# Eight packed dense experts instead of six, two token tiles behind the loop, a later second gate-up unit

### Which function is being tuned?

```python
probs = softmax(x @ gate_weight.T)                 # 32 experts
topv, topi = top_k(probs, 8); topv = topv / topv.sum()
active = topv * alpha >= 0.05                      # or the likeliest one, if none is active
combine[token, topi] = topv * active / sum(topv * active)
for w_gu, w_d, c_e in experts:                     # 2*96 x 256, 256 x 96
    g, u = split(x @ w_gu.T)
    acc = acc + (silu(g) * u) @ w_d.T * c_e[:, None]
```

### What does the change do?

Experts 24 to 31 become the dense ones, and 24 instead of 28 entries are left in the lists. Their 768 hidden columns are packed in three units of 256, so that a gate-up is 512 columns wide instead of 384 and a down contracts 128 instead of 96 rows. Two tiles run behind the loop, interleaved, and none in front. The second gate-up unit of the loop moves from slot 1 to slot 2, and its turn to between slots 2 and 3. The scaling of the early unit moves from GpSimd (4 operations) to ScalarE (48).

```diff
-ND = 6
-FIRST = 4
-ES = E - FIRST
+ND = 8
+DC = 2 * P
+ES = E - ND
...
+BEHIND = 2
...
-        BESIDE = NT - 2
+        BESIDE = NT - BEHIND - 1
         MIN_STEPS = BESIDE + 1
-        EARLY_UNITS, BEFORE_RANKS = NT, 10
+        EARLY_UNITS, BEFORE_RANKS = NT, 8
...
+        def behind(beside_tiles):
 
             for c in range(RING):
-                for f in beside_tiles.get(c, ()):
-                    f(DenseTile(-1))
+                for f in beside_tiles.get(c - 0.5, ()) + beside_tiles.get(c, ()):
+                    for j in range(BEHIND):
+                        f(BehindTile(j))
...
                 for c in range(RING):
+                    for f in beside.get(c - 0.5, ()):
+                        f(DenseTile(i + 1))
                     for lag, f in stages:
                         f(Block(i, RING + c - lag, word, RING - 1 + c - lag))
                     for f in beside.get(c, ()):
...
# TensorE
-            beside_tiles = {0: (dense_gate_up(1), dense_turn_h(0)), 1: (dense_down(0), dense_gate_up(2), dense_turn_h(1)),
-                            2: (dense_down(1), dense_turn_h(2)), 3: (dense_down(2),)}
-            in_front(beside_tiles)
+            beside_tiles = {0: (dense_gate_up(1), dense_turn_h(0)), 1: (dense_down(0), dense_turn_h(1)),
+                            2: (dense_down(1), dense_gate_up(2)), 2.5: (dense_turn_h(2),), 3: (dense_down(2),)}
...
# ScalarE
+            for t in range(NT):
+                for lo, hi, e in segments(0):
+                    ins = eng.activation(early_h[:, t, lo:hi], early_h[:, t, lo:hi], ACT.Copy, scale=cw[:, t, e:e + 1])
+                ins.then_inc(F.dense_pool, 1)
...
-            beside_tiles = {0: (dense_silu(1), dense_copy_h(0)), 1: (dense_silu(2), dense_copy_h(1)), 2: (dense_copy_h(2),)}
+            beside_tiles = {0: (dense_silu(1), dense_copy_h(0)), 1: (dense_copy_h(1),), 2: (dense_silu(2),), 2.5: (dense_copy_h(2),)}
...
# VectorE
-                    for e in range(2):
+                    for lo, hi, e in segments(p):
                         ins = eng.scalar_tensor_tensor(
-                            out=dense_h[:, p - 1, e, :], in0=dense_s[:, e, :],
...
+                            out=dense_h[:, d.ring, p - 1, lo:hi], in0=dense_s[:, d.ring, lo:hi],
...
-            beside_tiles = {0: (dense_hidden(1),), 1: (dense_hidden(2),), 3: (dense_add,)}
+            beside_tiles = {0: (dense_hidden(1),), 2: (dense_hidden(2),), 3: (dense_add,)}
...
# SyncE, before the second accumulator is read into xnT
+                if (i + 1) * U > NT - BEHIND:
+                    eng.wait_ge(F.dense_pe, BehindTile(BEHIND - 1).pe(4))
```

More of the change, by code:

```diff
@@ L104, in now, with build @@
         return self.base + self.n
-def build(nc, x, wa, wb, gate, wgu, wd, alpha, const, out):
+def build(nc, x, wa, wb, gate, wgu, wd, wdd, alpha, const, out):
     _, const_at = const_table()
@@ L141, in build @@
         wb_sb = sb("wb_sb", [P, 4, KC, D])
-        wd_sb = sb("wd_sb", [INTER, E * D])
+        wd_sb = sb("wd_sb", [P, E * D])
+        wd_dense = wd_sb[:, ES * D:ES * D + ND * INTER // P * D].rearrange("p (c n) -> p c n", n=D)
         alpha_sb = sb("alpha_sb", [P, 1])
@@ L180, in build @@
         cw = sb("cw", [P, NT, E])
-        early_h = sb("early_h", [P, NT, 2 * INTER])
+        early_h = sb("early_h", [P, NT, DC])
         experts_part = ctx
@@ L193, in build @@
         act = per_expert("act")
-        dense_g = sb("dense_g", [P, 2, 2, INTER])
-        dense_u = sb("dense_u", [P, 2, 2, INTER])
+        dense_g = sb("dense_g", [P, 2, DC])
+        dense_u = sb("dense_u", [P, 2, DC])
         two = sb("logit_prob", [P, 2 * NT * E])
@@ L231, in build @@
         hT = sb("hT", [INTER, 2, P])
-        dense_s = sb("dense_s", [P, 2, INTER])
-        dense_h = sb("dense_h", [P, 2, 2, INTER])
-        dense_hT = sb("dense_hT", [INTER, 3, 2 * P])
         yo = sb("yo", [P, RING, D])
+        pad_to_loaded = sb("pad_to_loaded", [P, 1280])
+        dense_s = sb("dense_s", [P, BEHIND, DC])
+        dense_h = sb("dense_h", [P, BEHIND, 2, DC])
+        dense_hT = sb("dense_hT", [P, BEHIND, 3, DC])
         ctx.close()
@@ L535, in __init__, with nth, pe, act @@
             def __init__(self, g):
-                self.g, self.turn, self.t = g, g + 1, NT - 1 if isinstance(g, int) and g < 0 else g
+                self.g, self.t, self.ring, self.banks = g, g, 0, (PDG, PDY, PH)
             def pe(self, n):
-                return EARLY_UNITS + 6 * self.turn + n
+                return EARLY_UNITS + 6 * self.g + n
             def act(self, n):
-                return EARLY_UNITS + 5 * self.turn + n
+                return EARLY_UNITS + 5 * self.g + n
             def dve(self, n):
-                return 3 * self.turn + n
-        def in_front(beside_tiles):
-            for c in range(RING):
-                for f in beside_tiles.get(c, ()):
-                    f(DenseTile(-1))
+                return 3 * self.g + n
+        class BehindTile:
+            def __init__(self, j):
+                self.g, self.t, self.j, self.ring = None, NT - BEHIND + j, j, j
+                self.banks = ((PDG, PDY, PH), (PGU[0], PGU[1], PX))[j]
+            def nth(self, n):
+                return BEHIND * (n - 1) + self.j + 1 if n > 0 else 0
+            def pe(self, n):
+                return EARLY_UNITS + 6 * (NT - BEHIND) + self.nth(n)
+            def act(self, n):
+                return EARLY_UNITS + 5 * (NT - BEHIND) + self.nth(n)
+            def dve(self, n):
+                return 3 * (NT - BEHIND) + self.nth(n)
+        def behind(beside_tiles):
+            for c in range(RING):
+                for f in beside_tiles.get(c - 0.5, ()) + beside_tiles.get(c, ()):
+                    for j in range(BEHIND):
+                        f(BehindTile(j))
+        def dense_cols(p):
+            return slice(ES * GU + p * 2 * DC, ES * GU + (p + 1) * 2 * DC)
+        def segments(p):
+            at = range(p * DC, (p + 1) * DC)
+            cuts = [at[0]] + [n for n in at[1:] if n % INTER == 0] + [at[-1] + 1]
+            return [(a - p * DC, b - p * DC, ES + a // INTER) for a, b in zip(cuts, cuts[1:])]
         def pipeline(eng, steps, stages, words=False, beside_tiles={}, written_out=False):
@@ L558, in pipeline @@
             for c in range(RING):
+                for f in beside_tiles.get(c - 0.5, ()):
+                    f(DenseTile(0))
                 for lag, f in stages:
@@ L618, in early_gate_up @@
                 for k in range(KC):
-                    ins = eng.matmul(ps[:, d.bank, 0:2 * GU], xnT[:, k, d.t * P:(d.t + 1) * P], wgu_sb[:, k, 0:2 * GU],
+                    ins = eng.matmul(ps[:, d.bank, :], xnT[:, k, d.t * P:(d.t + 1) * P], wgu_sb[:, k, dense_cols(0)],
                                      start=k == 0, stop=k == KC - 1)
@@ L667, in experts_tensor @@
             ins.then_inc(F.made, 1)
-            eng.wait_ge(s_wd, 16)
-            eng.wait_ge(F.dense_pool, EARLY_UNITS + NT // U)
+            eng.wait_ge(s_wd, 32)
+            eng.wait_ge(F.dense_pool, EARLY_UNITS + NT)
             def dense_gate_up(p):
@@ L675, in run @@
                     for k in range(KC):
-                        ins = eng.matmul(ps[:, PDG, 0:2 * GU], xnT[:, k, d.t * P:(d.t + 1) * P],
-                                         wgu_sb[:, k, p * 2 * GU:(p + 1) * 2 * GU], start=k == 0, stop=k == KC - 1)
+                        ins = eng.matmul(ps[:, d.banks[0], :], xnT[:, k, d.t * P:(d.t + 1) * P],
+                                         wgu_sb[:, k, dense_cols(p)], start=k == 0, stop=k == KC - 1)
                     ins.then_inc(F.dense_pe, 1)
@@ L682, in run @@
                 def run(d):
-                    turned = RING * d.g + p - 1
-                    wait_past(eng, F.hT, turned)
+                    if d.g is not None:
+                        wait_past(eng, F.hT, RING * d.g + p - 1)
                     if p > 0:
                         eng.wait_ge(F.dense_added, d.dve(p))
+                    wait_past(eng, F.dense_act, d.act((0, 2, 3)[p]) if p > 0 or d.g is None or d.g > 0 else 0)
                     for e in range(2):
-                        h = early_h[:, d.t, e * INTER:(e + 1) * INTER] if p == 0 else dense_h[:, p - 1, e, :]
-                        ins = eng.transpose(ps[0:INTER, PH, (1 + e) * P:(2 + e) * P], h, ident[:, :])
+                        h = early_h[:, d.t, e * P:(e + 1) * P] if p == 0 else dense_h[:, d.ring, p - 1, e * P:(e + 1) * P]
+                        ins = eng.transpose(ps[:, d.banks[2], (1 + e) * P:(2 + e) * P], h, ident[:, :])
                     ins.then_inc(F.dense_pe, 1)
@@ L694, in run @@
                 def run(d):
-                    eng.wait_ge(F.dense_act, d.act((2, 4, 5)[p]))
+                    eng.wait_ge(F.dense_act, d.act((2, 3, 5)[p]))
                     if p == 0:
@@ L698, in run @@
                     for e in range(2):
```

(74 more changed lines are left out.)

### What did one profiled run look like?

One profiled execution on the slowest core, in us unless ns is written; L12 is line 12 of the kernel. 1 busy time (PEld: TensorE's weight loads), 2 busy tenths in 40 slices (PEclk: granted clock), 3 DMA queues, 4 the chain that ended last, 5 costly groups with the idle time before them and its releaser, 6 DMA issues.

```text
span 1147.7 us, 24110 instructions
## 1 busy us (share of the span) xinstructions
PE 954.5 (83%) x6668; PEld 742.0 (65%) x6669; DVE 664.1 (58%) x2556; ACT 492.5 (43%) x1237; POOL 632.1 (55%) x724
## 2 busy tenths in 40 slices
PE   5879679999998437999999999998775899999970
PEld 4667447777775326777777777776744577777740
DVE  4365963333333277888888888885469533333333
ACT  2223333333333145677667667766233133333320
POOL 1012314888888644666666666665122168888871
PEclk9987789999999658999999999999587899999985
DMA  8970002555555540000000000000520035555557
GB/s 328 289 247 23 10 22 48 88 89 88 89 88 89 69 146 1 2 2 2 2 1 3 1 2 2 2 2 2 226 77 0 23 74 89 87 89 88 88 76 234
DMA packets 56767, 82.83 MB, mean 72 GB/s; under 512 B 9472, under 2 KB 51712, under 8 KB 56064
## 3 DMA queue, kind: packets, MB, share of 16 engines
q0 software_dynamic: 25344, 36.78, 19.5%
q1 hardware_dynamic: 30608, 43.14, 11.2%
q10 hardware_dynamic: 720, 1.65, 0.4%
HBM read 48.37 MB, written 33.18 MB: 71 GB/s over the span
## 4 chain that ended last, share of the span: by engine, by line
PE 25%; DVE 15%; DMA 12%; issue 8%; POOL 1%; SPq 1%; ACT 1%; DVEq 0%; POOLq 0%; ACTq 0%
DMA acc<-yo,sidx 9%; DVE ps L1542 4%; PE ps L1367 4%; PE ps L1337 3%; PE ps L1352 3%; PE ps L1296 2%; DMA wgu_sb<-wgu 2%; DVE top L1542 2%; DVE low1h L940 1%; PE ps L1300 1%; PE ps L1311 1%; PE ps L1305 1%; PE ps L676 1%; PE ps L619 1%; PE ps L699 1%
## 5 line engine op out<-in xcount | busy, mean ns | idle before, releaser
L1542 DVE CUSTOM_DVE_ANT_0 ps<-ps,cst 128x256 f32<-128x256 f32 x512 | 205.8, 450 | 50.4 <-PE ps L1337 48.8
L1073 POOL DMA_INDIRECT acc<-yo,sidx x132 | 209.2, 1585 | 46.1 <-issue 28.8
L1633 POOL TENSOR_SCALAR_AFFINE_SELECT expd<-expd 128x512 f32<-128x512 f32 x256 | 158.4, 637 | 104.0 <-ACT expd L1485 99.7
L1063 POOL DMA_INDIRECT xg<-table,gidx x132 | 130.2, 986 | 136.4 <-DVE gidx L979 84.6
L1485 ACT ACTIVATE expd<-ps 128x512 f32<-128x512 f32 x256 | 148.0, 603 | 75.1 <-PE ps L1352 74.2
L992 DVE COPY sidx<-idx 128x1 uint32 (+1 forms) x132 | 20.2, 153 | 191.9 <-DMA acc<-yo,sidx 191.9
L724 PE MATMUL ps<-wgu_sb,xgT 128*128 x528 | 113.9, 339 | 2.4 <-issue 0.9
L699 PE MATMUL ps<-wd_sb,dense_hT 96*128 96x256 f32 x384 | 101.0, 386 | 2.8 <-ACT dense_hT L785 2.8
L676 PE MATMUL ps<-wgu_sb,xnT 128*128 128x384 f32 x256 | 98.7, 509 | 0.5 <-DVE dense_h L1000 0.4
L742 PE MATMUL ps<-wd_sb,hT 96*128 x264 | 89.1, 421 | 2.8 <-issue 0.7
L724 PEld LDWEIGHTS ps<-wgu_sb,xgT 128*128 128x128 f32 x528 | 84.6, 194 | 9.3 <-issue 8.9
(11 more groups left out here) (226 smaller groups left out, 2033.5 us busy)
## 6 DMA issues: line engine op xcount, KB each, us to landing
wgu_sb<-wgu SPq DMA_DIRECT2D x2, 6144.0 KB, 18.7
acc<-zeros SPq DMA_DIRECT2D x4, 2176.0 KB, 28.7
expd<-acc SPq DMA_DIRECT2D x8, 512.0 KB, 6.5
xnT<-acc SPq DMA_DIRECT2D x16, 256.0 KB, 6.8
wd_sb<-wd SPq DMA_DIRECT2D x1, 3072.0 KB, 33.0
xg<-table,gidx POOLq DMA_INDIRECT x132, 2.9
acc<-yo,sidx POOLq DMA_INDIRECT x132, 3.8
x_res<-x SPq DMA_DIRECT2D x4, 512.0 KB, 10.3
```

What stands on the lines that cost most here:

```text
L1063: eng.indirect_dma_start(out=xg[:, b.u, :], out_offset=None, in_=table, in_offset=bass.IndirectOffsetOnAxis(ap=gidx[:, b.u:b.u + 1], axis=0))\
L1073: eng.indirect_dma_start(out=F.accs[b.u % NACC], out_offset=bass.IndirectOffsetOnAxis(ap=sidx[:, b.u:b.u + 1], axis=0), in_=yo[:, b.u, :], ...
L1542: eng.tensor_tensor_reduce(out=scores, in0=scores, in1=cc(f"mask{at.slot}"), scale=1.0, scalar=-BIG, op0=ALU.add, op1=ALU.max, accum_out=t ...
L1633: eng.affine_select(out=e, in_=e, compare_op=ALU.is_ge, fill=0.0, base=0, pattern=[[0, 4], [-sign, P]], channel_multiplier=sign).then_inc( ...
```

### How long did it take before?

| what | value |
|---|---|
| median of 3 runs | 1145.75 us (1144.93 to 1148.97) |
| the profiled execution, its time and its span | 1149.76 us, 1147.7 us |
| TensorE matmul busy | 954.5 us, 83% |
| VectorE, ScalarE, GpSimd busy | 58%, 43%, 55% |
| gathers and scatters of blocks, both layers | 132 each |
| scatter: GpSimd's time for one, issue to landing | 1585 ns, 3.8 us |

### What was predicted before the run?

It took TensorE, busy 59.03 of 60 us, to bound the expert loop, scatters pacing almost as tightly. Dearer steps +14 us a layer, less about 2 for an earlier start, gave +12 a layer, +24 in all: 1169 us, range 1143 to 1188.

### Did it help?

Change in run time: +3.8%.

The changed kernel takes 1190.32 us (median; 1188.55 to 1192.75) against 1147.36 us measured beside it for the kernel before: a ratio of 1.0375, 95% interval 1.0357 to 1.0393, or 43 us more. The forecast was 1169 us with a range of 1143 to 1188. One of the four executions of the kernel with the late turn (the last experiment) ran slow, 1641.56 us at a mean granted clock of 0.555 where the others had 0.93, and is left out of its time.

The account below looks back on a forecast made before the run.

Parts of the forecast that it names:

- The turn would follow its gate-up at once, and TensorE stand about 1.3 us a tile.: Expert loop, last unit: silu and products lie between gate-up and turn, so TensorE stands about 1.3 us.
- A step with a tile would take 14.3 us.: Expert loop: 12.4 + 0.97 + 1.3 - 0.4 = 14.3 us a step, 14 steps taking 200 us against 186.
- 1.3 less 0.4: TensorE's stall before the turn, 1.3 us, less 0.4 us a step of existing gather waits that may be swallowed.
- TensorE bounds the loop, so that wider gate-ups lengthen every step.: Expert loop: work or waits on TensorE lengthen a step; gate-ups of 1.93 instead of 1.45 us add 0.97 us a tile.
- One group of four blocks fewer in each layer.: Expert loop: one group of four blocks goes in each layer, leaving as many steps without a tile as before.
- The loop starts 2 us earlier a layer without the tile in front.: Ahead of the loop: start about 2 us earlier a layer, gathers and the low clock keeping most of the gain.
- Smaller lists and a longer early unit about cancel.: Ahead of the loops: savings from smaller lists and the cost of a longer early unit about cancel, no net time.
- The two tiles behind cost nothing.: After the loop: the two tiles run while the last scatters land, counted as nothing.
- The way named to the other side: Expert loop: scatters alone set 12.4 us steps, existing waits absorb the stall, saving 12 us a layer, about 1122 us; faster 0.16.

Follow-up runs that it names:

- the late turn: Changed kernel with the second gate-up left in slot 2 but the tile's last turn and its copy moved behind the block's work of slot 3; 1176.1 us, ratio 1.0261.

### Why was the prediction right in direction and 21 us short?

The kernel became slower because its second gate-up moved right in front of its turn on TensorE, while silu and products on two other engines lie between: of 43 us, the place of that gate-up accounts for all. With the gate-up put back one slot earlier, and everything else as changed, the kernel took 1147.06 us, the time of the kernel before. The forecast fell short by another step, the number of blocks, which it took to fall and which did not.

- *The turn would follow its gate-up at once, and TensorE stand about 1.3 us a tile.* Right: the trace shows 1.29 us in each step with a tile. Although the turn is written one slot later, its place in TensorE's order is the same as before, behind the second unit's down; it is the gate-up that came up right in front of it. Moving the slot alone in the kernel before cost 23.6 us, with a stall of 1.15 us a step.
- *A step with a tile would take 14.3 us.* Measured 14.42, but by luck, as a sum of parts that were mis-sized and made up for one another. The step before was 12.74 us, not 12.4. The wider gate-ups, charged with 0.97 us a tile, cost 0.12 us: with the old place the step is 12.86 us. And the stall costs 1.56 us, not 1.3 less 0.4.
- *TensorE bounds the loop, so that wider gate-ups lengthen every step.* Wrong for the kernel before: there the pacer was GpSimd, which issued a gather and a scatter every 3.18 us with no gap above 0.30 us. TensorE had slack, though it was busy 59.03 us of 60. An estimate of it: with the old place, TensorE's work fills the step of 12.86 us; a wide gate-up lets the next operation start after 1.72 us and a narrow one after 1.29, and two of them a step make 0.86 us, so the narrow step's work is about 12.0 us, 0.7 under the floor. The Trainium skill says in Perfetto Trace Analysis, "Identifying the Most-Contended Engine", that TensorE's matmul busy share is not a good measure of how close it is to its peak; this trace agrees: 59.03 us of 60 before, and with a third more gate-up columns a step only 0.12 us longer.
- *One group of four blocks fewer in each layer.* This is the step that failed and put the time outside the range. It was assumed, and the profile before could not show it: how many blocks go depends on which experts leave the lists. With experts 24 to 31 dense the gathers stayed at 132. With experts 0 to 7 dense they fell to 124 and the time by 25.3 us, two groups of four at 12.74 us. 1169 plus these 25 is 1194 us, against 1190 measured; the steps with a tile had been priced some 3 us a layer too dear, 14 a layer where 14 steps of 14.42 less 15 of 12.74 us make 11.
- *The loop starts 2 us earlier a layer without the tile in front.* Not for that reason: the first scatter followed the first gather by 25.0 us in the second layer before and after, and by 26.8 and 26.7 us in the first. The tile in front had filled the wait for the first gather, which TensorE now spent standing (7.89 us in the second layer). Its first gate-up there then took 3.10 us, later 1.88: the granted clock was 0.50, the lower level of 1.2 GHz, until 929 us and 1.00, that of 2.4 GHz, from 930.
- *Smaller lists and a longer early unit about cancel.* Not quite: in the second layer the way from the ranks to the first gather (VectorE making the lists) went from 48.2 to 45.8 us, although VectorE waited 5.79 us instead of 0.89 for its columns, behind eight early gate-ups instead of six. In all the first gathers came 1.5 and 1.7 us sooner, near the 2 us a layer that the sum took off for the front tile: that size came out by luck.
- *The two tiles behind cost nothing.* Right in the second layer: last scatter to last sum took 21.3 us before and 21.6 after.

The way named to the other side was that scatters alone set the step and the stall falls into waits which exist already. Scatters and gathers did set the step, but the stall found no room: with the wider gate-ups TensorE's own work already took 12.86 us, above GpSimd's 12.74. And the 12 us a layer that it counted for fewer steps were not there, as no group of blocks went. With the gate-up in its old place and experts 0 to 7 dense, so that one group a layer did go, the kernel took 1122.12 us, the 1122 named for this way.

### What carries over to other kernels?

When an operation moves in an engine's order, write down what then stands directly in front of each consumer: a chain over three engines between two neighbours in one queue is paid in every turn of the loop, less what slack the engine has there, while the same chain with one slot of other work between left no wait in these runs. Find the floor of a loop by adding up one turn of each engine's operations and gaps; work added to an engine with slack under that floor (here a third more gate-up columns) is nearly free, a wait longer than the slack is not. And where the amount of work follows the data, as with blocks per expert rounded up to groups of four, a count must be read or bounded both ways before it goes into a sum.

### What did the runs show of the hardware that was not expected?

GpSimd's queue had a steady price per indirect DMA in these loops: 0.99 us for a gather and 1.59 us for a scatter of 128 rows, and never less than 0.30 us between two. GpSimd counts as busy only 48.42 of 60 us while it sets the pace, as the gaps are not counted. The Trainium skill says in DMA: Bandwidth & Descriptors, "SWDGE vs HWDGE vs iDMA", that indirect and accumulating DMAs are issued from GpSimd, where software writes their descriptors. In this trace all 132 gathers and 132 scatters stand on GpSimd; what it does in the 0.99 and 1.59 us no run here shows.

VectorE was faster where GpSimd was at rest. The 14 comparisons that pick the list entries took 6.36 us in the second layer before, while GpSimd ran four products from 865.46 to 871.24 us; three of them took about 1512 ns, where the median is 255. In the first layer before, only the comparison that began beside GpSimd's last product was long: it took 1582 ns from 129.12 us on, the product ended at 130.64, and the other 13 took 251 to 255 ns each. The 12 of the second layer after, where the scaling runs on ScalarE and GpSimd is at rest, took 2.16 us. No run moved the scaling alone. The two lines are of the kernel before, from the timelines of both engines:

```profile
865.46 5.78 POOL L1048 TENSOR_TENSOR early_h<-early_h,cw 128x768 f32<-128x768 f32 x4
...
866.68 6.36 DVE L925 TENSOR_SCALAR pick<-first_high,cst 128x172 f16<-128x172 f16 x14
```

The Trainium skill describes in SBUF — State Buffer, "SBUF: two separate sides", a pair of ports that VectorE, in its faster modes, shares with GpSimd: whichever starts first holds it for its whole instruction. The longest comparison, 1582 ns, and the mean GpSimd product, 1476 ns, fit that; which mode the comparisons ran in no trace here shows.

A wait of TensorE costs more than the idle time that the trace names: 1.29 us named and 1.56 us lost a step with the gate-up in slot 2, 0.47 us named and 1.13 us lost with the late turn. Why stays open.
